# Thirty-eight stored units in place of thirty-six in a mixture-of-experts block, with a new instruction order

## The edit

`STORE` goes from 36 to 38: units 36 and 37 (third batch, experts 4 and 5, first half) are stored as well. SBUF gets two more places of 2 KB per partition, ahead of the second batch's normalised tokens, so that the new units lie over nothing that is still read. By the rules of the code their layer-2 outputs go through ScalarE into SBUF and are weighed by GpSimd, not in PSUM by VectorE; one more low part of a stored unit goes to GpSimd and one to VectorE, and the low part of layer 1 of unit 37 to GpSimd. `PLAN` is written anew for all engines.

```diff
-STORE = 36
+STORE = 38
...
         s_p, sb = scope()
+        sb("room", [P, STORE - 36, BANK])
         xn_second = [sb(f"xn_{kind}1", [C, N], F32R) for kind in ("hi", "lo")]
...
-    "route_T": (235,),
-    "route_parts": (237, 238),
-    "spread": (240, 241, 242, 245),
-    "layer3_stored": (249, 251, 252, 256, 259, 263, 266, 267, 275, 278, 279, 283, 284, 285, 288, 289, 298, 299, 300,
-        302, 310, 316, 317, 320, 324, 325, 331, 332, 337, 338, 342, 349, 352, 357, 358, 359),
+    "route_T": (237,),
+    "route_parts": (239, 240),
+    "spread": (245, 247, 248, 251),
+    "layer3_stored": (255, 256, 257, 263, 264, 268, 272, 273, 277, 283, 294, 296, 298, 299, 300, 304, 305, 306, 309,
+        310, 316, 317, 318, 320, 323, 324, 325, 335, 336, 337, 339, 340, 346, 348, 353, 354, 356, 360),
...
-    "route_copy": (147,),
-    "route_high": (149, 150),
-    "spread_copy": (153, 156, 157, 162),
+    "route_copy": (147,),
+    "route_high": (153, 155),
+    "spread_copy": (157, 160, 161, 163),
...
-    "low1_pool": (11, 13, 16, 19, 21, 22, 25, 27, 29, 31, 32, 33, 35, 36, 37, 39, 40, 42),
+    "low1_pool": (11, 14, 16, 19, 21, 23, 24, 27, 30, 31, 32, 34, 35, 36, 37, 39, 41, 42, 43),
...
-    "weigh_stored": (43, 44, 45, 48, 49, 50, 52, 53, 55, 56, 58, 59, 60, 62, 63, 65, 66, 69, 70, 71, 73, 74, 76, 77,
-        79, 80, 81, 82, 83, 85, 87, 88, 90, 91, 92, 94),
-    "stored_low_even": (46, 47, 51, 54, 57, 61, 64, 67, 68, 72, 75, 78, 84, 86, 89, 93, 95, 96),
+    "weigh_stored": (44, 45, 46, 49, 50, 51, 53, 54, 56, 57, 59, 60, 62, 63, 65, 66, 67, 68, 69, 70, 72, 74, 75, 78,
+        80, 81, 82, 85, 86, 87, 89, 90, 91, 93, 95, 96, 98, 99),
+    "stored_low_even": (47, 48, 52, 55, 58, 61, 64, 71, 73, 76, 77, 79, 83, 84, 88, 92, 94, 97, 100),
```

More of the change, by code:

```diff
@@ L79 @@
     "busy": (0, 1, 2, 3, 4, 5, 6, 7, 8, 9, 10, 11, 12, 13, 14, 15, 16, 17, 18, 19, 20, 21, 22, 23, 24, 26, 27, 28, 29,
[L80 to L83, removed]
+        30, 31, 32, 33, 34, 36, 37, 38, 39, 41, 42, 43, 44, 47, 49, 50, 51, 52, 55, 58, 59, 60, 62, 63, 64, 66, 67,
@@ L84 @@
+        68, 70, 71, 72, 73, 74, 75, 76, 77, 79, 80, 82, 83, 84, 86, 88, 89, 92, 93, 95, 96, 97, 98, 99, 100, 102, 103,
+        106, 107, 108, 109),
+    "sum": (25, 35, 45, 46, 48, 85, 101, 117, 122, 128, 135, 136, 144, 154, 167, 172, 175),
     "wr_mean": (40,),
[L85 to L91, removed]
@@ L92 @@
-    "values": (92, 93, 147, 149, 188, 189, 218, 219),
-    "x1_T": (95, 104, 153, 154, 191, 192, 221, 224),
-    "xn_T": (103, 122, 160, 161, 199, 200, 233, 234),
[3 rows of a table removed]
-    "logits": (110, 167, 203, 227),
[3 rows of a table removed]
-    "logits_T": (116, 170, 204, 229),
-    "route_T": (235,),
-    "route_parts": (237, 238),
-    "spread": (240, 241, 242, 245),
-    "layer3_stored": (249, 251, 252, 256, 259, 263, 266, 267, 275, 278, 279, 283, 284, 285, 288, 289, 298, 299, 300,
-        302, 310, 316, 317, 320, 324, 325, 331, 332, 337, 338, 342, 349, 352, 357, 358, 359),
@@ L108 @@
[L108 to L127, removed]
[4 rows of a table removed]
@@ L132 @@
-    "logits_add": (82, 132, 152, 166),
-    "low_bo": (163,),
-    "route_shift": (167,),
-    "route_share": (168,),
[L136 to L141, removed]
@@ L142 @@
-    "add_experts": (210, 211, 230, 231, 255, 256, 281, 282),
+    "proj": (53, 127, 156, 188),
+    "key_rows": (54, 132, 171, 207),
+    "scores": (56, 130, 160, 194),
+    "weights_T": (57, 61, 65, 69),
+    "se1": (78, 139, 176, 211),
+    "se2": (81, 140, 178, 212),
+    "attn_T": (87, 145, 181, 216),
+    "values": (90, 91, 147, 149, 184, 186, 218, 220),
+    "x1_T": (94, 105, 152, 155, 187, 189, 221, 225),
+    "xn_T": (104, 124, 162, 163, 196, 197, 232, 234),
[3 rows of a table added]
+    "logits": (112, 166, 201, 227),
[3 rows of a table added]
@@ new lines @@
+    "logits_T": (121, 169, 204, 231),
+    "route_T": (237,),
[3 more added lines that the diff above has]
+        310, 316, 317, 318, 320, 323, 324, 325, 335, 336, 337, 339, 340, 346, 348, 353, 354, 356, 360),
+    "layer3": (None,) * 38 + (259, 261, 269, 278, 279, 285, 286, 287, 291, 295, 308, 313, 314, 315, 319, 329, 331,
+        333, 343, 349, 350, 358, 359, 361, 362, 363),
@@ new lines @@
+    "stats": (0, 1, 2, 3, 5, 6, 7, 8, 10, 11, 12, 13, 15, 16, 17, 19, 27, 28, 29, 30, 42, 43, 44, 46, 47, 48, 51, 52,
+        56, 58, 59, 62, 64, 66, 67, 68, 70, 71, 73, 75, 79, 80, 82, 83, 86, 89, 90, 91, 98, 99, 100, 102, 105, 106,
+        109, 111, 112, 117, 118, 120, 124, 126, 127, 128),
+    "var": (4, 9, 14, 18, 21, 33, 49, 54, 63, 69, 78, 85, 94, 104, 116, 125, 130),
+    "wr_centre": (20,),
+    "newton": (22, 23),
+    "prm_var": (24,),
+    "centre": (25, 76, 107, 138),
+    "k_copy": (26, 81, 115, 143),
@@ new lines @@
+    "top": (31, 34, 87, 88, 119, 131, 146, 147),
+    "low_weights": (32, 35, 37, 40),
+    "gate_sum": (36, 38, 92, 93, 133, 134, 153, 154),
+    "se_in": (39, 95, 135, 155),
+    "se_relu": (41, 97, 137, 156),
+    "gate": (45, 101, 139, 158),
+    "x1": (50, 55, 108, 110, 140, 142, 161, 162),
+    "norm_t": (53, 61, 114, 144, 164),
+    "xn_low": (57, 77, 122, 123, 148, 150, 169, 171),
[4 rows of a table added]
+    "logits_add": (72, 129, 151, 165),
+    "low_bo": (159,),
+    "route_shift": (166,),
+    "route_share": (168,),
@@ new lines @@
+    "route_low": (172, 174),
+    "stored_low_odd": (177, 183, 189, 193, 198, 205, 218, 222, 224, 228, 232, 234, 236, 243, 248, 254, 260, 267, 273),
+    "weigh": (None,) * 38 + (178, 180, 184, 186, 191, 194, 199, 200, 206, 208, 212, 215, 219, 223, 229, 237, 238, 244,
+        246, 252, 258, 263, 264, 268, 272, 274),
+    "low2": (None,) * 38 + (181, 182, 188, 190, 196, 197, 203, 204, 210, 211, 214, 217, 221, 231, 233, 240, 242, 247,
+        249, 255, 261, 265, 269, 271, 275, 276),
+    "add_experts": (226, 227, 235, 251, 256, 257, 277, 278),
@@ L143 @@
     "column": (0,),
-    "root": (1, 2, 3, 4, 5, 17, 20, 27, 33, 37, 46, 47, 54, 63, 66, 81, 88),
+    "root": (1, 2, 3, 4, 5, 16, 20, 24, 32, 37, 44, 48, 54, 61, 74, 81, 85),
     "prm_root": (6,),
     "w1_sum": (7,),
[L147 to L154, removed]
@@ L155 @@
-    "xn_rest": (23, 38, 74, 110, 143),
-    "xn_copy": (24, 41, 78, 80, 112, 113, 146, 154),
[5 rows of a table removed]
-    "logits_copy": (32, 85, 116, 141),
-    "high_wo": (128,),
-    "high_bo": (133,),
+    "q_copy": (8, 46, 71, 100),
+    "scale_weights": (9, 10),
+    "high_weights": (11, 12, 14, 17),
+    "exp": (13, 15, 50, 52, 83, 87, 117, 118),
+    "se_exp": (18, 57, 91, 123),
+    "attn_T_copy": (19, 60, 94, 127),
+    "x1_copy": (21, 27, 66, 69, 99, 101, 133, 137),
+    "root_t": (22, 26, 70, 102, 136),
+    "xn_rest": (23, 33, 73, 105, 141),
@@ L165 @@
+    "xn_copy": (25, 41, 77, 78, 108, 110, 145, 151),
[5 rows of a table added]
+    "logits_copy": (36, 82, 113, 139),
+    "high_bo": (124,),
+    "high_wo": (130,),
     "route_exp": (144,),
     "route_copy": (147,),
-    "route_high": (149, 150),
-    "spread_copy": (153, 156, 157, 162),
[L169 to L172, removed]
@@ L173 @@
-    "pick": (0, 1, 2, None, None, 7, 8, 10, 12, 15, 17, 18, 20, 23, 24, 28, 30),
+    "route_high": (153, 155),
+    "spread_copy": (157, 160, 161, 163),
+    "stored_high": (165, 166, 168, 171, 173, 177, 178, 180, 183, 185, 188, 191, 193, 201, 202, 205, 206, 207, 209,
+        210, 211, 214, 215, 217, 218, 219, 220, 225, 227, 228, 233, 234, 236, 237, 240, 242, 246, 249),
+    "high2": (None,) * 38 + (169, 170, 174, 176, 181, 184, 189, 190, 195, 196, 198, 200, 204, 213, 216, 222, 223, 229,
+        231, 235, 239, 243, 245, 248, 250, 251),
@@ L174 @@
+    "pick": (0, 1, 2, None, None, 7, 8, 10, 13, 15, 17, 18, 20, 22, 26, 28, 29),
     "params": (3,),
@@ L176 @@
     "scale_second": (5, 6),
-    "xn_first": (9, 14, 26, 34, 41),
-    "low1_pool": (11, 13, 16, 19, 21, 22, 25, 27, 29, 31, 32, 33, 35, 36, 37, 39, 40, 42),
+    "xn_first": (9, 12, 25, 33, 40),
+    "low1_pool": (11, 14, 16, 19, 21, 23, 24, 27, 30, 31, 32, 34, 35, 36, 37, 39, 41, 42, 43),
     "low_wo": (38,),
-    "weigh_stored": (43, 44, 45, 48, 49, 50, 52, 53, 55, 56, 58, 59, 60, 62, 63, 65, 66, 69, 70, 71, 73, 74, 76, 77,
-        79, 80, 81, 82, 83, 85, 87, 88, 90, 91, 92, 94),
-    "stored_low_even": (46, 47, 51, 54, 57, 61, 64, 67, 68, 72, 75, 78, 84, 86, 89, 93, 95, 96),
+    "weigh_stored": (44, 45, 46, 49, 50, 51, 53, 54, 56, 57, 59, 60, 62, 63, 65, 66, 67, 68, 69, 70, 72, 74, 75, 78,
+        80, 81, 82, 85, 86, 87, 89, 90, 91, 93, 95, 96, 98, 99),
+    "stored_low_even": (47, 48, 52, 55, 58, 61, 64, 71, 73, 76, 77, 79, 83, 84, 88, 92, 94, 97, 100),
 }
```

## The program it belongs to

```python
x = x + conv_ref(ln_c(x), Wq, bq, Wk, W1, W2)      # attention over channels, 8 heads, and a squeeze gate
t = to_tokens(x)                                    # (B, H*W, C)
t = t + ffn_ref(ln_t(t), ...)
# ffn_ref:
feat = jnp.mean(x, axis=0)                          # over the 4 batches
w = softmax(feat @ Wr + br)                         # routing weights, 8 experts
h = relu(bn(einsum('bfd,edh->bfeh', x, W1) + b1))   # layer 1
h = relu(bn(einsum('bfeh,ehk->bfek', h, W2) + b2))  # layer 2
y = einsum('bfeh,ehd->bfed', h, Wo) + bo            # layer 3
out = einsum('bfed,fe->bfd', y, w)
```

## Where the time went without the edit

| what | value |
|---|---|
| time, median of 3 runs | 246.12 us (246.01 to 246.19) |
| the profiled execution's own time | 245.38 us |
| its span on the slowest core | 243.6 us |
| TensorE busy | 228.5 us (94%) |
| VectorE busy | 195.9 us (80%) |
| ScalarE busy | 160.6 us (66%) |
| GpSimd busy | 143.0 us (59%) |
| granted TensorE clock, eight cores | 0.986 to 0.993 |

### One profiled run, no edit

How to read it: one execution, slowest core, us unless ns; L and a number is a source line. 1 busy time by engine, 2 the same in 40 slices (tenths; PEclk the granted TensorE clock), 3 DMA queues, 4 the chain that set the end, 5 groups by cost and what they waited for, 6 DMA issues and landing times.

```text
span 243.6 us, 5005 instructions; the slowest of 8 cores (241.7 to 243.6 us)
## 1 busy us (share of the span) xinstructions
PE 228.5 (94%) x1645; PEld 178.4 (73%) x1645; DVE 195.9 (80%) x512; ACT 160.6 (66%) x391; POOL 143.0 (59%) x190
## 2 busy tenths in 40 slices
PE   8489999899999999999989998999998999999994
PEld 8478879766777886678757866687776777887873
DVE  0489599998998999664855686688995999999894
ACT  2102883385987689996899989866573665765650
POOL 4144503456566365724224653999999999999220
PEclk9959999999999999999999999999999999999999
DMA  5999999455778950000200000845002002002002
GB/s 179 258 289 316 374 332 287 169 182 174 225 262 214 308 205 2 3 0 3 88 1 0 4 0 5 200 130 190 1 1 86 3 0 86 1 0 89 0 0 86
DMA packets 7488, 28.95 MB, mean 119 GB/s; under 512 B 976, under 2 KB 1064, under 8 KB 5544
## 3 DMA queue, kind: packets, MB, share of 16 engines
q1 hardware_dynamic: 7464, 28.64, 37.2%
HBM read 26.51 MB, written 2.13 MB: 118 GB/s over the span
## 4 chain that ended last, share of the span: by engine, by line
PE 45%; DVE 18%; POOL 15%; DMA 7%; issue 7%; ACT 5%; SPq 1%; DVEq 0%; POOLq 0%; ACTq 0%
POOL h L689 9%; DMA table_sb<-table 7%; PE ps L736 5%; POOL stored_lo L693 5%; DVE bn L1131 4%; PE ps L831 4%; PE ps L715 4%; PE ps L739 4%; PE ps L718 4%; PE ps L737 4%; PE ps L716 3%; PE ps L844 2%; DVE x_pos L1215 2%; DVE stored_lo L1295 2%; PE ps L775 2%
## 5 line engine op out<-in xcount | busy, mean ns | idle before, releaser
L1131 DVE BATCH_NORM_STATS2 bn<-ring 128x6 f32<-128x256 f32 x128 | 44.3, 411 | 10.6 <-DMA ring<-x_pos 10.5
L689 POOL TENSOR_TENSOR h<-h,w_buf 128x512 f32<-128x512 f32 x36 | 49.9, 1411 | 2.8 <-ACT w_buf L1094 2.8
L682 POOL TENSOR_TENSOR h_lo<-h_raw,h_hi 128x512 fp32r<-128x512 f32 x18 | 23.2, 1291 | 28.6 <-ACT h_hi L1051 28.6
L1053 ACT ACTIVATE h_hi<-ps 128x512 fp32r<-128x512 f32 x46 | 27.4, 600 | 13.0 <-PE ps L739 11.4
L1290 DVE SCALAR_TENSOR_TENSOR h_lo<-ps,h_hi 128x512 fp32r<-128x512 f32 x46 | 31.1, 683 | 4.5 <-ACT h_hi L1053 4.2
L693 POOL TENSOR_TENSOR stored_lo<-h,stored_hi 128x512 fp32r<-128x512 f32 x18 | 25.7, 1433 | 7.4 <-ACT stored_hi L1070 7.4
L736 PE MATMUL ps<-h_hi,w_hi 128*128 128x512 f32 x64 | 28.1, 439 | 0.5 <-ACT h L1063 0.5
L1063 ACT ACTIVATE h<-ps,prm 128x512 f32<-128x512 f32 x36 | 24.4, 687 | 5.3 <-PE ps L739 4.9
L1070 ACT ACTIVATE stored_hi<-h 128x512 fp32r<-128x512 f32 x36 | 22.4, 632 | 8.3 <-POOL h L689 6.2
L944 PE MATMUL ps<-zeros 128*128 128x128 f32 x170 | 26.3, 311 | 1.0 <-POOL zeros L634 1.0
L715 PE MATMUL ps<-xn_hi,w_hi 128*128 128x512 f32 x64 | 26.9, 420 | 0.2
(11 more groups left out here) (155 smaller groups left out, 501.8 us busy)
## 6 DMA issues: line engine op xcount, KB each, us to landing
ring<-x_pos SPq DMA_DIRECT2D x15, 1024.0 KB, 7.3
w_buf<-route_rows SPq DMA_DIRECT2D x12, 256.0 KB, 10.1
x<-x_chan SPq DMA_DIRECT2D x4, 512.0 KB, 10.9
x_own<-x_own_in SPq DMA_DIRECT2D x4, 512.0 KB, 11.4
out<-x SPq DMA_DIRECT2D x8, 256.0 KB, 2.1
ring<-x_pos SPq DMA_DIRECT2D x2, 512.0 KB, 14.8
w_T_sb<-w_T SPq DMA_DIRECT2D x2, 512.0 KB, 15.8
wqk_sb<-wqk_T SPq DMA_DIRECT2D x1, 512.0 KB, 17.9
```

The costliest lines, as they stand in the source:

```text
L689: pool.tensor_tensor(h2[a][:], h2[a][:], w_buf[:, e, columns(j)], ALU.mult).then_inc(stored_weighed, 1)
L1131: op = dve.bn_stats(bn6[:, n % 2, h], chunk_view(k)[:, h].rearrange("p c j -> p (c j)"))
```

## Timing with the edit

The edit cost 1.1% of the run time.

The kernel with 38 stored units takes 249.24 us (247.78 to 249.46, 4 runs) against 246.16 us before: ratio 1.0112, 95% interval 1.0081 to 1.0143. Run again beside the experiments on another chip it took 248.24 us against 245.49 us, ratio 1.0100 (1.0074 to 1.0126). It is slower by 2.5 to 3.1 us, and the predicted range ended at 247.0 us. Executions in which the cores of a die showed a lower granted clock (255 us and above) are left out of every time and ratio here.

The account below looks back on a forecast made before the run. The prediction took TensorE, nearly full in a fixed order, as the bound where the change acts. From 246.1 us it took off 1.0 us of regained idle time and added 0.3 us for GpSimd: 245.4 us, range 244.3 to 247.0 us.

Parts of the forecast that it names:

- Two more weighings, one more low part of a stored unit and one more of layer 1: On GpSimd: added work of 5.5 us, the last of it fitting into idle time before the first weighing, 4.3 us left.
- TensorE is the bound: TensorE idles 0.75 us at 148 to 152 us and 1.17 us at 180 to 187 us; about 1.0 us returns.
- That stretch was taken as full: From 187 to 222 us TensorE idles only 0.27 us, so nothing was to be had there.
- GpSimd's added 4.3 us and its later start of 2.4 us: Near the end: together 6.7 us, just what the slack holds, against 6.4 us of GpSimd waits.
- 0.3 us is charged for that: At the end: cost for filled GpSimd slack, the last stored low part being needed seven steps before TensorE's end.
- VectorE loses two weighings and two splits: Behind 187 us: less VectorE work helps keep that full stretch tight; no size in us given.
- The later start comes from ScalarE's steps ahead of the first copy of the weight rows: About four more ScalarE steps of 0.60 us there can start GpSimd's weighings up to 2.4 us later.
- The strongest way to the other side: At the end: GpSimd limits, last low part about 1.5 us late, 247.0 us; slower by over 0.2% had chance 0.29.

## Looking back

### Why the prediction was wrong

The prediction was 245.4 us; the kernel took 249.2 us beside 246.2 us.

**The main cause is GpSimd's added work, which stands on the path to the end.** Two more weighings, one more low part of a stored unit and one more of layer 1 were put at 5.5 us; in the mean of the cores GpSimd's work grew by 6.3 us. This leaves GpSimd without a gap from 162 us to 236.7 us; before, it had a wait of 5.8 us just ahead of its last low part. With four weighings in this stretch done on 8 of their 512 columns (the rest left unweighed), which takes off what the change had added behind the weights (GpSimd's work for the stored units is 76.5 us in the mean of the cores, as in the kernel before, in place of 81.6 us), and nothing else changed, the time fell from 248.24 to 245.33 us, 0.9995 of before (0.9979 to 1.0011). The Trainium skill says the same of the direction to look in ("Perfetto Trace Analysis", Optimization Strategies): when TensorE waits for other engines, those that block the path are to be relieved. The trace agrees: 4.4 us of its weight loads' waits were for GpSimd's low parts.

Step by step:

- *TensorE is the bound and has 1.9 us of idle time where the change acts; half of it, 1.0 us, comes back.* The size was right where GpSimd does not stand in the way: from the copy of the weights to the last addition the kernel before took 92.5 us in the mean of the cores, the kernel with the four weighings cut 91.5 us. Of the two places only one gave it. The idle time at 180 to 187 us is gone; that at 148 to 152 us moved with the routing steps to 152 to 156 us (0.62 us in place of 0.06 us). In the kernel as it is, the gain is made and lost again: 45 us behind the copy of the weights TensorE is 1.0 us ahead of the kernel before, counted by the products that it still has to run (mean of the cores), and at its last product 1.7 us behind it. Between 187 and 222 us it ran 143 products in place of 148. That stretch was taken as full, with nothing to be had in it; with the four weighings cut, TensorE ran 152 products there.
- *GpSimd's added 4.3 us and its later start of 2.4 us, 6.7 us together, are just what its 6.4 us of waits hold; 0.3 us is charged for that.* This is the step that failed, the term that was mis-sized. What the load costs is 2.9 us (248.24 against 245.33 us with 5.1 us of it cut). The sum of waits was taken as slack that could be filled to the brim. It cannot: 5.8 of the 6.4 us lay ahead of the very last low part, and what counts is how early each low part is. In the kernel before, GpSimd's low parts of stored units, from the ninth on, were done 2.1 to 6.7 us before TensorE's product with them (mean of the cores). In the kernel after, six of the last twelve were done 0.7 us or less before it, and TensorE's weight loads waited for GpSimd seven times in place of three. Both terms were also too small: GpSimd's first low part of a stored unit came 11.1 us behind the copy of the weights in place of 7.6 us, 3.5 us later and not 2.4 us, and its work for the stored units grew by 5.1 us and not 4.3 us, as its weighings became longer (1.45 us in place of 1.41 us each).
- *VectorE loses two weighings and two splits, which helps keep the stretch behind 187 us tight.* The runs do not bear this out: between 187 and 222 us its busy time fell from 32.1 to 29.4 us, while TensorE ran fewer products there, and between 222 and 236 us it rose from 12.7 to 14.0 of 14 us.
- *The later start comes from ScalarE's steps ahead of the first copy of the weight rows.* Right as far as it went: those steps did stand in front, and the first weighing came 6.2 us behind the weights in place of 3.5 us. It was not the price, though: with them moved behind, the first weighing came at 3.9 us, but the first low part still at 11.5 us, as ScalarE's first high part of a stored unit kept its late place, and the kernel took 248.84 us (1.0138 of before). With GpSimd's load cut, the late start was made up: 20 to 30 us behind the copy of the weights TensorE was about 1 us behind the kernel before, at 45 us 1.3 us ahead of it.
- *Nothing ahead of the weights was charged.* That was left out, and it costs about 1 us. In the profiles beside the result the new order of the same steps has the weights copied 1.2 us later in the mean of the cores (148.3 against 147.1 us), although the last batch's means begin 1.6 us sooner (106.4 against 108.0 us). In a second profile of the same kernel they are copied at 147.1 us, so a single pair does not settle it; on the two chips of the further runs, though, the four kernels with the new order have the copy at 147.1 to 148.0 us, and the three in which the old order was put back have it at 146.4 to 146.5 us. Fewer steps of layers 1 and 2 stand ahead of the last batch's projection in TensorE's new order (42 in place of 47), and TensorE must do them between the links of the last batch's attention. With the order of before put back for this part, the time fell by 1.4 us (ratio 1.0138 to 1.0082, with the routing steps moved up in both) and by 0.5 us (0.9995 to 0.9973, with the four weighings cut in both; these intervals overlap widely). How these links and fillers interact was read from the milestones and not tried one by one.
- *The strongest way to the other side: GpSimd becomes the limit at the end, 247.0 us.* This is what happened, and its price was too low by more than 1 us, as it counted only the last low part's lateness and nothing ahead of the weights.

What stays open: how the loss behind the weights divides between GpSimd's load, the late place of ScalarE's first high parts, and the places at which TensorE's new order asks for the low parts. A kernel with those high parts moved up was not tried, nor one with all of GpSimd's work in which TensorE comes to the stored units later.

### What to carry to other kernels

A wait of an engine near its last step is slack of that step alone. Before more work is moved onto an engine, ask at every product it feeds how early it is, not how much it waits in sum; here 4.3 us of added work and a later start, against 6.4 us of waits, cost 2.9 us. A cut of work is a fair test only if it lies in the engine's gapless stretch: 5.1 us taken off inside it gave back 2.9 us, while with 4.8 us taken off ahead of it the kernel took 248.31 us, as the next wait grew to 3.45 us. And when a change comes with a new order of everything, compare the milestones ahead of the place where it acts, and in more than one profile: about 1 us of this loss was there before the first stored unit was weighed.

### What the runs showed of the hardware

An operation of GpSimd and a VectorE subtraction with both inputs in SBUF do not run side by side. VectorE's low part of a stored unit (line 1296 of after, 128x512) took between 0.68 and 1.75 us; the last one, with GpSimd at rest, 0.68 us. The one before it, and its neighbours on GpSimd, in the timeline of the slowest core:

```profile
233.72 1.29 POOL L690 TENSOR_TENSOR h<-h,w_buf 128x512 f32<-128x512 f32 x1
...
233.97 1.59 DVE L1296 TENSOR_TENSOR stored_lo<-h,stored_hi 128x512 fp32r<-128x512 f32 x1
...
234.98 1.74 POOL L694 TENSOR_TENSOR stored_lo<-h,stored_hi 128x512 fp32r<-128x512 f32 x1
...
238.63 0.68 DVE L1296 TENSOR_TENSOR stored_lo<-h,stored_hi 128x512 fp32r<-128x512 f32 x1
```

It begins at 233.97 us while a weighing of GpSimd runs to 235.01 us, and ends at 235.56 us, 0.55 us behind the weighing's end, nearly what it takes alone; GpSimd's next operation, listed from 234.98 us, takes 1.74 us in place of 1.28 us. It is so all along this core: the eighteen such subtractions that begin while GpSimd works end 0.55 to 0.64 us behind the GpSimd operation under way, and of GpSimd's 57 weighings and low parts 39 take 1.28 to 1.32 us and 17 take 1.73 to 1.84 us. So each such subtraction on VectorE also costs GpSimd some 0.45 us (1.74 - 1.28), and the eighteen of them some 8 us by that estimate: GpSimd's weighings have a mean of 1.45 us and a shortest of 1.28 us. By the same estimate the added low part on VectorE burdened GpSimd as well. The Trainium skill states the rule ("SBUF — State Buffer", Summary: rules for kernel authors): with two SBUF inputs on VectorE while GpSimd reads SBUF, the second to issue waits until the first is done. The rows above agree.
